# Self-attention scores, maxima and exponentials handed over by halves of a head group

## The edit

Scores, maxima and exponentials are counted in halves of a group (two heads). The first half of the next group's scores moves into the slot, behind the last transposes, for groups 1, 2 and 3 of a batch; group 0 keeps both halves at the slot's start. VectorE's maxima become four reductions of half the size each, and the first-half maxima of the next group stand ahead of the reciprocal sums of the present one. The semaphores `scores_psum`, `max_ready` and `exp_ready` count halves.

```diff
 def exponentials(g, gp, h):              # ScalarE
-    if h == 0:
-        act.wait_ge(max_ready, g + 1)
+    if h % 2 == 0:
+        act.wait_ge(max_ready, 2 * g + h // 2 + 1)
...
-    if h == G - 1:
+    if h % 2:
         last.then_inc(exp_ready, 1)
...
-def maxima(g, gp):                       # VectorE
-    dve.wait_ge(scores_psum, g + 1)
-    nc.vector.tensor_reduce(neg_max[gp][:, G:2 * G], scores[0:T, :, 0:2 * T], AX_X, ALU.max, negate=True)
-    nc.vector.tensor_reduce(neg_max[gp][:, 0:G], scores[0:T, :, 2 * T:3 * T], AX_X, ALU.max,
+def maxima(g, gp, half):
+    dve.wait_ge(scores_psum, 2 * g + half + 1)
+    h = slice(2 * half, 2 * half + 2)
+    nc.vector.tensor_reduce(neg_max[gp][:, G + 2 * half:G + 2 * half + 2], scores[0:T, h, 0:2 * T], AX_X,
+                            ALU.max, negate=True)
+    nc.vector.tensor_reduce(neg_max[gp][:, h], scores[0:T, h, 2 * T:3 * T], AX_X, ALU.max,
                             negate=True).then_inc(max_ready, 1)
...
 for s in range(NG):                      # VectorE, slot s
+    if here and s == 0:
+        maxima(4 * b, 0, 0)
     if here:
-        maxima(4 * b + s, s % 2)
+        maxima(4 * b + s, s % 2, 1)
...
     if prev:
         turn_probs(4 * b + s - 1, (s + 1) % 2, 3)
+    if here and s < NG - 1:
+        maxima(4 * b + s + 1, (s + 1) % 2, 0)
     if here:
         reciprocal_sums(4 * b + s, s % 2)
...
-def group_scores(b, c):                  # TensorE
+def half_scores(b, c, half):
     g = 4 * b + c
-    if c % 2 == 0:
+    if c % 2 == 0 and half == 0:
         pe.wait_ge(stack_loaded[c // 2], 256 * b + 256)
-    if isinstance(g, int) and g == 0:
+    if not (isinstance(g, int) and g == 0):
+        pe.wait_ge(exp_ready, 2 * g + half - 1)
+    elif half == 0:
         pe.wait_ge(consts_ready, 2)
-    else:
-        pe.wait_ge(exp_ready, g)
-    for h in range(G):
+    for h in (2 * half, 2 * half + 1):
...
 # TensorE's order; slot 0 shown, then slot 1 (slots 2 and 3 go alike)
-    group_scores(b, 0)
+    half_scores(b, 0, 0)
+    half_scores(b, 0, 1)
...
     turn_probs(4 * b - 1, 1, 2)
     turn_probs(4 * b - 1, 1, 3)
+    half_scores(b, 1, 0)
     project_qk(b + 1, 1, 1)
...
-    group_scores(b, 1)
+    half_scores(b, 1, 1)
...
     turn_probs(4 * b, 0, 2)
     turn_probs(4 * b, 0, 3)
+    half_scores(b, 2, 0)
     project_out(b - 1, 1, 1)
...
-    group_scores(b, 2)
+    half_scores(b, 2, 1)
```

More of the change, by code:

```diff
@@ L495, in rope @@
                                          [n ^ 1 for n in range(32)]).then_inc(qk_read, 1)
-            def maxima(g, gp):
-                dve.wait_ge(scores_psum, g + 1)
-                nc.vector.tensor_reduce(neg_max[gp][:, G:2 * G], scores[0:T, :, 0:2 * T], AX_X, ALU.max, negate=True)
-                nc.vector.tensor_reduce(neg_max[gp][:, 0:G], scores[0:T, :, 2 * T:3 * T], AX_X, ALU.max,
+            def maxima(g, gp, half):
[4 more added lines that the diff above has]
+                nc.vector.tensor_reduce(neg_max[gp][:, h], scores[0:T, h, 2 * T:3 * T], AX_X, ALU.max,
                                         negate=True).then_inc(max_ready, 1)
             def reciprocal_sums(g, gp):
-                dve.wait_ge(exp_ready, g + 1)
+                dve.wait_ge(exp_ready, 2 * g + 2)
                 nc.vector.reciprocal(rsums[gp][:], sums[gp][:]).then_inc(rsum_ready, 1)
@@ L737, in body @@
                     turn_probs(4 * b - 1, 1, 3)
+                if here:
+                    half_scores(b, 1, 0)
                 if ahead:
@@ L796, in body @@
                     turn_probs(4 * b + 1, 1, 3)
+                    half_scores(b, 3, 0)
                 if last:
@@ L810, in body @@
                 if here:
-                    group_scores(b, 3)
+                    half_scores(b, 3, 1)
                 if ahead:
```

## What the kernel has to compute

```python
x = x + _L0_attn_ref(_layernorm(x), w_qkv, w_out)   # self-attention, below
x = x + _L0_xattn_ref(_layernorm(x), ctx, Wq, Wk, Wv)
x = x + _L0_ffn_ref(_layernorm(x), w_gate, w_up, w_down)

# self-attention
q, k = rope(q), rope(k)
scores = einsum('bhqd,bhkd->bhqk', q, k) / sqrt(32)
scores = where(causal, scores, -1e9)
probs = softmax(scores)
attn = einsum('bhqk,bhkd->bhqd', probs, v)
out = attn.reshape(B, S, H) @ w_out
```

## The kernel as it stood

| what | before |
|---|---|
| median of 3 runs (lowest to highest) | 1456.59 us (1455.49 to 1458.06) |
| profiled execution: its own time; span | 1457.89 us; 1456.1 us |
| mean granted TensorE clock | 0.979 |
| TensorE matmul busy | 1384.2 us (95%) |
| VectorE, ScalarE, GpSimd busy | 977.8, 808.8, 499.5 us (67%, 56%, 34%) |
| exponentials of 2T columns (L375): idle of ScalarE before them | 121.6 us, until the maxima of L500 |
| stacking DMAs (512 issues): median from issue to landing | 2.3 us |

### Its profile

The page is one execution under the profiler, slowest core; times in us unless marked ns, Lnnn a source line. Parts: engine busy times, 40 slices in busy tenths (PEclk is TensorE's granted clock), DMA queues, the critical chain, the costliest instruction groups (busy, mean ns, idle before and its releaser), DMA issues. The chain is left out here.

```text
span 1456.1 us, 29418 instructions
## 1 busy us (share of the span) xinstructions
PE 1384.2 (95%) x10002; PEld 1095.5 (75%) x10042; DVE 977.8 (67%) x1953; ACT 808.8 (56%) x2099; POOL 499.5 (34%) x802
## 2 busy tenths in 40 slices
PE   6899999999999998959999999999995999999998
PEld 5788888888888886559999999999994444444443
DVE  4555556565566654348767776777664899999995
ACT  3566666666666666434344434443441666666665
POOL 4777777777777775200000000000000111111110
PEclk9899999999999999979999999999998999999999
DMA  6656766666666667176755665556534411122211
GB/s 205 162 150 162 179 171 168 160 167 167 167 167 167 163 173 202 50 207 196 225 198 178 197 211 186 176 194 213 177 101 134 161 67 65 65 71 80 65 65 44
DMA packets 110376, 220.43 MB, mean 151 GB/s; under 512 B 12832, under 2 KB 44048, under 8 KB 110320
## 3 DMA queue, kind: packets, MB, share of 16 engines
q1 hardware_dynamic: 110320, 219.70, 52.9%
HBM read 132.61 MB, written 28.31 MB: 111 GB/s over the span
## 5 line engine op out<-in xcount | busy, mean ns | idle before, releaser
L375 ACT ACTIVATE sa_probs<-sa_scores,sa_neg_max 112x224 f32<-112x224 f32 x256 | 118.8, 464 | 121.6 <-DVE sa_neg_max L500 121.6
L290 POOL TENSOR_TENSOR sa_probs<-sa_probs,sa_rsums 112x896 f32<-112x896 f32 x64 | 107.6, 1681 | 110.3 <-DVE sa_rsums L505 110.3
L43 POOL TENSOR_TENSOR rs_tmp<-mean_var,newton 112x2 f32<-112x2 f32 x32 | 6.3, 196 | 389.8 <-DVE mean_var L1218 384.2
L509 DVE COPY sa_probs_t<-sa_turned 112x336 f32<-112x336 f32 x128 | 64.2, 502 | 110.2 <-PE sa_turned L692 110.2
L1623 ACT ACTIVATE ff_gate<-ff_gate_psum,ff_scale_gate 128x512 f32<-128x512 f32 x112 | 74.4, 688 | 99.4 <-PE ff_gate_psum L1822 92.1
L1822 PE MATMUL ff_gate_psum<-ff_gate_w,ff_y_t 128*128 128x512 bf16 x421 | 110.9, 383 | 6.2 <-DMA ff_up_w<-w_ternary 4.8
L1828 PE MATMUL ff_up_psum<-ff_up_w,ff_y_t 128*128 128x512 bf16 x448 | 115.9, 381 | 0.0
L43 POOL TENSOR_TENSOR tile_tmp<-tile_mean_var,tile_newton 128x1 f32<-128x1 f32 x28 | 5.3, 189 | 316.2 <-DVE tile_mean_var L1668 257.6
L692 PE MATMUL sa_turned<-identity,sa_probs 112*112 112x112 f32 x768 | 97.4, 263 | 10.8 <-ACT sa_probs_t L384 8.2
L1344 PE MATMUL ca_bank<-ca_pt_hi,ca_ctx_hi 125*128 125x224 f32 x384 | 106.2, 276 | 1.5 <-DVE ca_pt_lo L1263 1.5
L1848 PE MATMUL ff_down_psum<-ff_down_w,ff_h_t 128*128 128x512 bf16 x435 | 102.0, 383 | 4.7 <-ACT ff_h_t L1633 2.0
(11 more groups left out here) (184 smaller groups left out, 4350.3 us busy)
## 6 DMA issues: line engine op xcount, KB each, us to landing
sa_stacked<-sa_parts SPq DMA_DIRECT2D x512, 112.0 KB, 2.3
ca_ctx_t_raw<-in_context_t SPq DMA_DIRECT2D x32, 750.0 KB, 8.1
ca_ctx_raw<-in_context SPq DMA_DIRECT2D x32, 750.0 KB
sa_w_raw<-in_w_pieces SPq DMA_DIRECT2D x16, 768.0 KB, 5.2
ca_w_piece<-in_w_pieces SPq DMA_DIRECT2D x16, 768.0 KB, 5.0
x_in<-in_x SPq DMA_DIRECT2D x16, 448.0 KB, 4.0
sa_x_res<-in_x SPq DMA_DIRECT2D x16, 448.0 KB, 4.7
x<-sa_x_out SPq DMA_DIRECT2D x16, 448.0 KB, 5.7
```

The lines of the kernel that those rows point to most:

```text
L290: nc.gpsimd.tensor_tensor(probs[gp][:, :, 0:2 * T], probs[gp][:, :, 0:2 * T], late, ALU.mult)
L375: nc.scalar.activation(probs[gp][:, h, 0:2 * T], scores[0:T, h, 0:2 * T], ACT.Exp, bias=neg_max[gp][:, G + h:G + h + 1], accum_out=sums[gp ...
L509: nc.vector.tensor_copy(probs_t[gp][:, h, :], turned[1][0:T, 0:3 * T]).then_inc(turned_dve, 1)
```

## Measured

Change in run time: +0.88%.

| what | before | after |
|---|---|---|
| median (lowest to highest) | 1457.32 us (1455.49 to 1460.59) | 1470.2 us (1468.94 to 1471.59) |
| ratio, 95% interval | | 1.0088 (1.0074 to 1.0101) |
| profiled execution: its own time; span | 1457.89; 1456.1 us | 1469.56; 1467.8 us |
| mean granted TensorE clock | 0.979 | 0.980 |
| idle of ScalarE before the exponentials of L375 | 121.6 us | 26.4 us |

The account below looks back on a forecast made before the run. The prediction took TensorE, busy throughout an ordinary batch, to bound the kernel. Switches +2, late stacks +1, first batch -3 and last batch +2 summed to 2 us more: 1458.5 us, range 1452 to 1466 us.

Parts of the forecast that it names:

- TensorE sets the time, and ScalarE's waits for the maxima are off its path: Ordinary batch: TensorE busy all 35.00 us, VectorE 20.71, ScalarE 23.68; starting exponentials earlier cannot shorten a batch.
- All that the split adds in an ordinary batch is a change of kind in three places, 0.03 to 0.07 us each: TensorE, three slots of each batch: one more switch between kinds of matmul, 45 places, about 2 us lost together.
- TensorE has no gap, as it is busy for all of the 35.00 us: Ordinary batch, TensorE: same matmuls at full clock and no gap for earlier exponentials to fill.
- The stack of group 2 lands just in time, about 1 us lost over the ordinary batches: Behind slot 1's transposes: 16 stacking DMAs land by about 337.2, needed at about 337.3; 0 to 0.2 us a batch.
- The first batch saves 3 us: First batch: TensorE's waits of 2.7 us for normalised probabilities and 1.7 us for a copy both shrink, 3 us saved.
- The last batch loses 2 us, with a stack wait of 3 us in place of 0.9: Last batch: group 2's stack is asked for two microseconds earlier, its 0.9 us wait becomes about 3, 2 us lost.
- The strongest way to end slower is a stack that lands late in each batch, 1467 us: Late stack: 0.4 us in 15 batches, plus some 3 us with a clock fall in the last; slower had chance 0.36.

## Looking back

### Why the prediction was wrong

The forecast was 1458.5 us, no change beyond 0.2%; the kernel took 1470.2, outside the range. The main cause: the scores of four heads, 1.08 us on TensorE, stood between the last accumulation into a PSUM work bank (PSUM is the memory that TensorE writes its results to) and that bank's next use, and covered the time in which VectorE read it. With half of them moved ahead of that accumulation, TensorE waits three times in each batch, 0.1 us each, with a slow first pair of matmuls after it: twice for the bank, and once for the low part of the attended values, which VectorE makes too late for a product that now comes sooner. With the moved halves of groups 1 and 3 put back between the two uses, still early and with as many matmuls and switches, a batch fell from 35.63 to 35.05 us, the 13 batches behind the first one by 6.4 us together in the profiled executions, and the kernel to 1462.6 us, 7.6 of the 12.9 us. The second cause is the last batch, about 5 us.

In the forecast's terms, for the two profiled executions, which are 11.7 us apart: the ordinary batches were to cost 2 us for switches and 1 us for late stacks and cost 9.1 us; the first batch was to save 3 us and saved 1.0; the last was to lose 2 us and lost 5.3; and the later stages, the same code, took 1.7 us less.

Point by point:

- *TensorE sets the time, and ScalarE's waits for the maxima are off its path.* Right. ScalarE's wait fell from 121.6 to 26.4 us and the kernel slowed down. With the hand-over by halves kept and nothing moved, it took 1456.5 us, ratio to before 0.9989 (0.9978 to 1.0001).
- *All that the split adds in an ordinary batch is a change of kind in three places, 0.03 to 0.07 us each.* This is the step that failed. The term itself was right, 0.09 us for the three. But the forecast counted what moves on TensorE and not what the moved work had covered where it stood: 0.46 us to spare for one VectorE reader and 0.31 us for another, with 0.52 us of scores taken away. The two times to spare could be read from the trace of the kernel before. What the forecast put at nothing, TensorE's waits for VectorE with what follows them, measured 0.58 us a batch.
- *TensorE has no gap, as it is busy for all of the 35.00 us.* The number was right, the reading of it not. In the changed kernel TensorE is busy for 35.63 of 35.63 us, its three waits included: a pair of matmuls is shown with 0.62 us and its successor starts 0.46 us later, so a wait shorter than that overlap leaves no hole in the matmuls' rows. Performance Expectations in the Trainium skill's Trainium Kernel Development and Optimization says that the matmul row's busy time is a bad measure for how close a kernel is to its limit, since matmuls are pipelined; the trace agrees, with these 35.63 us.
- *The stack of group 2 lands just in time, about 1 us lost over the ordinary batches.* Right: two of the 13 batches wait, 0.27 and 0.59 us.
- *The first batch saves 3 us.* It saved 1.0 us by its end; from its first scores to that end it took 34.7 us in place of 35.9. The wait for the copy behind ScalarE's exponentials went, as forecast (1.7 us). The wait for the normalised probabilities stayed (2.65 to 2.61 us), since GpSimd multiplies and adds the rotary parts of queries and keys before it normalises, from 47.73 to 50.07, and the earlier exponentials did not hurry that. And TensorE asked for its first stack 1.5 us before it landed, against 0.3, after a stretch that the change does not touch; soon after that stop the granted clock was 0.63 for 4.6 us, against 1.00 before the change, which cost about 1.6 us. The forecast had no term for it. That it belongs to the change is not shown: with the statistics moved on VectorE, the stop was 0.51 us and the clock stayed at 1.00; with group 2's half alone put back, the stop was 1.62 us and the clock 0.65.
- *The last batch loses 2 us, with a stack wait of 3 us in place of 0.9.* The mechanism was right, the size too small: the wait was 4.25 us, and the end of self-attention grew by 5.3 us. TensorE asked for the stack 0.8 us after the last of its DMAs had been issued, against 2.8 us before: the 2 us of the forecast. But it could go on only 5.0 us after that issue, against 3.7, which is 1.3 us more of waiting, and then the clock fell, with a mean of 0.53 for 3.6 us, about 1.6 us more. The forecast had named such a fall, but only in its strongest way to end slower and not in its sum. With the first half of group 2 alone put back to its slot's start, the wait was 1.15 us, that end 91.3 us (91.8 before the change), and the kernel 1465.1 us. The issue of these 16 DMAs begins 0.4 us behind that of a weight load of 1024 KB, which took 6.6 us to land, and their median from issue to landing was 5.1 us (4.7 before the change), against 2.3 us over the whole kernel. Why they landed later than before the change stays open.
- *The strongest way to end slower is a stack that lands late in each batch, 1467 us.* The kernel ended slower still and by another way: only two ordinary batches waited for a stack.

The 0.57 us as one sum over an ordinary batch: 0.10 us gained by the halves, around the second transposes of slot 1 (that an earlier copy of ScalarE did it is likely but not shown), 0.09 us lost by switches, 0.58 us lost by uncovered waits.

### What to carry to other kernels

Before work is moved on the engine that sets the time, ask what it covers where it stands: take the last write of each shared buffer, the reader's end and the next write, and see how much is to spare without the moved piece. A piece taken from such a place should go to another between the same two uses of the buffer. On TensorE look for short waits in the steps between starts and not in busy time: at full clock a step of 0.46 us that became 0.56 was all that showed in the matmuls' rows, and one weight load in three named its wait. Where TensorE stood still for longer, at the ends of the pipeline, the slower clock afterwards has to be counted too: about 1.6 us behind the 4.25 us wait here.

### What the runs showed of the hardware that was not expected

- A blocked product costs more than its wait. The second half of the output projection started 0.10 us late, and its first pair of matmuls then took 0.56 us to the next start in place of 0.46. With the wait taken away by VectorE's order alone, the pair was back at 0.46 us.
- The same small wait came back in batch after batch at one place, and each was for a bank that VectorE still had to read or for what it made of one. Identifying Performance Opportunities in the Trainium skill's Perfetto Trace Analysis says that a gap that repeats on the engine that should be saturated can mean that there isn't enough PSUM or SBUF for the next tile. That would fit the two waits of about 0.11 us on the second work bank, though here they show as late starts and not as gaps; a third bank was not tried, and the waits also went with the same two banks, once scores stood between their uses.
- After the 4.25 us wait of the last batch, the matmuls that add the mask ran at 0.43 and 0.39 us, against 0.26 to 0.30 us in an ordinary batch. TensorE had stood still before it, and the mean granted clock of the 3.64 us behind it was 0.53, which is almost all at 1.2 GHz, the lower of the two levels. Before the change the wait at this place was 0.89 us, and the clock behind it stayed at 1.00.
